# Layer 3's dense products in float32r parts, its edge weights spread by TensorE, the top parts of layers 2 and 3 by ScalarE

## The chip, the cores and the metric

The kernel runs on one core of one Trainium2 chip. The metric is the device time of one execution in microseconds (us); the table further down gives the runs of the kernel before. Engines are named as in the profile: PE is TensorE (PEld its weight loads), DVE is VectorE, ACT is ScalarE, POOL is GpSimd, and SP is the queue that issues most of the transfers.

## What is computed

Three graph layers over 100,000 nodes and 25,000 edges, each followed by a batch norm, behind a layer norm and in front of a residual sum:

```python
def _graph_conv(x, src, dst, ew, Wrel, brel, Wroot, n):
    agg = jax.ops.segment_sum(ew[:, None] * x[src], dst, num_segments=n)
    return agg @ Wrel + brel + x @ Wroot
...
h = jnp.maximum(_layernorm(x, axis=-1), 0.0)
xn = _bn(h, g0, be0)
h = _bn(relu(_gcn_conv(xn, src, dst, edge_weight, W1, b1, n)), g1, be1)
h = _bn(relu(_graph_conv(h, src, dst, edge_weight, Wrel2, brel2, Wroot2, n)), g2, be2)
h = _bn(relu(_graph_conv(h, src, dst, edge_weight, Wrel3, brel3, Wroot3, n)), g3, be3)
return x + h
```

Layer 2 has 256 channels in and out, layer 3 has 256 in and 128 out. All data is float32.

## The kernel before

Channels lie on the partitions. The kernel runs in phases: setup, norm, layer 1, layer 2, layer 3, output. In layers 2 and 3 every node goes through the dense product `x @ Wroot` as if it had no edge (98 tiles of 1,024 nodes, `dense_layer`), and the nodes that are the end of an edge are computed once more with their sums (49 chunks of 512 edges, `edge_layer`); the output phase puts the second over the first. The scale of the batch norm before a layer is folded into that layer's weights by `fold`, at the end of the phase before.

**Order.** `side_by_side` puts the two streams of a phase on all engines. On each engine `pipeline` walks through turns. A turn holds one dense tile, every second turn also one edge chunk ahead of it, so two dense tiles (call them A and B) stand back to back between two chunks. Each step of a stream has a lag in tiles or chunks, which says how many turns after its load it stands on its engine; engines run in order, and the only ties between them are the waits. `late` lets the first eight tiles pass at half rate.

**Dense layer.** A tile has `per` units: one unit is one 128x512 block of the output (channel half m, column half c). In layer 2 `per` is 4, in layer 3 it is 2. PE writes unit u into PSUM bank u % 2, ACT takes it out with a Relu (L1035), DVE takes its statistics (L1046), SP stores the tile (L993). So PE can begin unit u only when the Relu of unit u - 2 is done, across the border between tiles as well. In layer 2 (`split`) the product is made of float32r matmuls: DVE makes `top` (the tile rounded to float32r, L1065) and `rest` (what is left, L1067), and six matmuls make one unit: three terms for each of two channel blocks (L1023). In layer 3 the same line multiplies plain float32, two blocks for one unit. `top` and `rest` have two tiles' room, so the parts of a tile wait for the products of the tile two before. SP's load of a tile (L989) waits until the products of the tile four before are done.

**Edge layer.** For one chunk in layer 3: POOL gathers rows (L1175), PE turns them (L1203) and adds the product of the sources (L1208), ACT takes out two Relus (L1320) and makes two affine copies (L1327), DVE multiplies those by the edge weights (L1283) and scans them into sums (L1295), PE multiplies masks, nodes and sums (L1235, L1240), ACT takes the Relu (L1352), DVE the statistics (L1300). The weights of the edges come as a row that the transfer repeats on all 128 partitions (`ed_coef`, L1136).

Of the kernel before, what the change touches and what calls it, by code (L numbers as in the profile page):

```python
# [23 lines left out]
FP = mybir.dt.float32  # L24
FR = mybir.dt.float32r
# [6 lines left out]
P = 128  # L32
# [159 lines left out]
def build(nc, x, src, dst, ew, prm, out):  # L192
# [47 lines left out]
    with keep:  # L240
# [5 lines left out]
        zero_row = sb("zero_row", [P, 2 * TC])  # L246
# [4 lines left out]
        wparts = [sb(f"wroot2_{n}", [C, 2, H1], FR) for n in ("top", "rest")]  # L251
# [10 lines left out]
        inv_c = sb("inv_deg_src_cols", [P, ET])  # L262
        rounds_first = sb("rounds_first", [1, 2, EI], I32)
        rounds_norm = sb("rounds_norm", [1, 3, EI], I32)
        ones = sb("ones", [P, 128])
# [3 lines left out]
        moments = sb("moments0", [C, TC])  # L269
# [7 lines left out]
        wroot[2], wfold[1] = front_sb("wroot2", [C, 2, H1]), front_sb("w1_fold", [C, 1, H1])  # L277
        mval = front_sb("map_values", [P, ET, 2])
        src_c = front_sb("src_cols", [P, ET], I32)
        ew_c = front_sb("weight_cols", [P, ET])  # L280
# [8 lines left out]
        with Phase(nc, "setup") as ph:  # L289
# [16 lines left out]
            above, count = ph.sb("above", [1, EI, DI - 1]), ph.sb("rounds", [1, 5, EI])  # L306
            pst, pst2, pst3, pst4 = ph.pb("ps", 1), ph.pb("ps2", 1), ph.pb("ps3", 1), ph.pb("ps4", 5)
# [661 lines left out]
        def dense_layer(ph, n, kb, mb, h_in, h_out, ps):  # L969
# [7 lines left out]
            spl = ph.slots("dn_split", NS)  # L977
            split = n == 2
            ahead = late + split
            hi = ph.sb("dn_hi", [C, NS, kb, W])  # L980
            if split:
                top, rest = (ph.sb(f"dn_{x}", [C, 2, kb, W], FR) for x in ("top", "rest"))
            ho = ph.sb("dn_ho", [C, NS, mb, W])

            def sync(sp):
                def load(i, j):
                    wait_use(sp, mm[j], i - 1, per)
                    k = i * NS + j
                    sp.dma_start(hi[:, j, :, :], h_in[k]).then_inc(got[j], 16)  # L989

                def store(i, j):
                    wait_use(sp, rl[j], i, per)
                    sp.dma_start(h_out[i * NS + j], ho[:, j, :, :]).then_inc(sto[j], 16)  # L993

                def end():
                    for j in range(NS):
                        sp.wait_ge(sto[j], 16 * uses(NS, j))

                return NS, [(late, load), (ahead + 3, store)], end

            def tensor(pe):
                def products(i, j):
                    wait_use(pe, got[j], i, 16)
                    if split:
                        wait_use(pe, spl[j], i, 2 * kb * CH)
                    for u in range(per):
                        m, c = divmod(u, CH)

                        if u >= 2:
                            wait_use(pe, rl[j], i, per, u - 1)  # L1010
                        else:
                            i1, j1 = before(i, j, 1, NS)
                            wait_use(pe, rl[j1], i1, per, per - 1 + u)
                        o = ps[:, u % 2, 0:CW]
                        mc, cc = slice(m * C, (m + 1) * C), slice(c * CW, (c + 1) * CW)
                        terms = [(wf[:, k, mc], hi[:, j, k, cc]) for k in range(kb)]
                        if split:

                            w_top, w_rest = wparts
                            terms = [(a[:, k, mc], b[:, k, cc]) for k in range(kb) for a, b in  # L1020
                                     ((w_top, top[:, j % 2]), (w_top, rest[:, j % 2]), (w_rest, top[:, j % 2]))]
                        for t, (a, b) in enumerate(terms):
                            ins = pe.matmul(o, a, b, start=t == 0, stop=t == len(terms) - 1)  # L1023
                        ins.then_inc(mm[j], 1)

                return NS, [(ahead, products)], None

            def scalar(act):
                def relu(i, j):
                    wait_use(act, sto[j], i - 1, 16)  # L1030
                    wait_use(act, st[j], i - 1, per)
                    for u in range(per):
                        m, c = divmod(u, CH)
# [4 lines left out]
                return NS, [(ahead, relu)], None  # L1038

            def vector(dve):  # L1040
# [11 lines left out]
                return NS, [(ahead + 1, statistics)], end  # L1052

            def vector_split(dve):
                def parts(i, j):


                    wait_use(dve, got[j], i, 16)
                    i2, j2 = before(i, j, 2, NS)
                    wait_use(dve, mm[j2], i2, per)  # L1060
                    for u in range(kb * CH):
                        k, c = divmod(u, CH)
                        cc = slice(c * CW, (c + 1) * CW)
                        x_u, top_u = hi[:, j, k, cc], top[:, j % 2, k, cc]
# [4 lines left out]
                return NS, [(late, parts)], None  # L1069

            work = dict(sync=sync, tensor=tensor, scalar=scalar, vector=vector, late=late)
            return (dict(vector=vector_split, late=late), work) if split else work


        def edge_layer(ph, n, ps, slots):
# [17 lines left out]
            gate_l = ph.sem("ed_gate_load")  # L1093
# [6 lines left out]
            cf = ph.sb("ed_coef", [C, slots, CW])  # L1100
# [19 lines left out]
            BS, BD, BT, BG = 3, 5, 7, 2  # L1120

            def sync(sp):
# [57 lines left out]
            def tensor(pe):  # L1180
# [77 lines left out]

                stages = [(l_dst, table(0))] if n < 3 else []
                stages += [(l_dst, dst)]  # L1260
                stages += [(l_dst, table(1))] if n == 2 else []
# [5 lines left out]
            def vector(dve):  # L1267
# [11 lines left out]
                def sums(i, j):  # L1279
                    wait_use(dve, in_b[j], i, 32)  # L1280
# [20 lines left out]

                stages = [(l_dst, statistics)]
                stages += [(l_turn, source_z)] if n == 2 else []
# [60 lines left out]
        def fold(ph, n, blocks, groups, weight, folded, b_in, b_out, ps=None):  # L1364
# [25 lines left out]
            def vector(dve):  # L1390
# [50 lines left out]
                if n == 1:  # L1441
                    w_top, w_rest = wparts
# [142 lines left out]
        with Phase(nc, "l2") as ph:  # L1585
            ps = ph.pb("ps", 8)

            splitting, dense = dense_layer(ph, 2, 2, 2, h1, h2, ps)
            side_by_side(ph, DI, [splitting, edge_layer(ph, 2, ps, ES), dense],
# [30 lines left out]
```

## Time and profile before

| what | us |
|---|---|
| median of three runs (3767.93 to 3781.3) | 3773.61 |
| the profiled execution | 3772.99 |
| its span, first to last instruction | 3771.2 |
| layer 2, from its first load to its last statistics | 1338.8 to 2446.5 |
| layer 3, likewise | 2472.9 to 3233.8 |
| output | 3251.7 to 3771.2 |

Times in the trace are microseconds from the start of the span. The page's busy shares are means over phases with different limits, so the phases are read one by one. Matmul records overlap, since their ends are modelled; the distance between the starts of two records tells what one costs.

### The profile page before, as it was taken

The page shows a single profiled execution, that of the slowest core. Times are in us where ns is not written, and L with a number is a line of the kernel's source. Part 1 is how long each engine was busy: PE and PEld are TensorE (multiplying, and loading weights), DVE is VectorE, ACT ScalarE, POOL GpSimd, SP SyncE. Part 2 cuts the span into 40 slices and gives each one's busy share as a digit, 9 for nine tenths or more (in the row PEclk, how much of TensorE's full clock was granted, in tenths as well). Part 3 has the DMA queues.
Part 4 walks back from the last instruction along what each step waited for, and adds up shares of the span by engine and source line. Part 5 has one row for each costly group of instructions (what it writes and reads, how often), then busy time and mean ns, then how long its engine had stood idle before and what let it go on. Part 6 is the DMA issues. An engine that isn't in the chain of part 4 may idle for free. (4 is left out here: it accounts for less than half of the span.)

```text
span 3771.2 us, 48909 instructions
## 1 busy us (share of the span) xinstructions
PE 3055.5 (81%) x11465; PEld 1843.7 (49%) x11465; DVE 2404.1 (64%) x5337; ACT 1854.7 (49%) x3090; POOL 1328.4 (35%) x1194
## 2 busy tenths in 40 slices
PE   3565658899889869999999999969999999554543
PEld 3455534444444446666666666534444444333332
DVE  6576647787677868888888888734444444433332
ACT  4586736666666525555555555423443444233331
POOL 1444545554455222111211211023322231067475
PEclk9787879999999979999999999989999999655555
DMA  6586658888888779999999999779999999799997
GB/s 202 199 278 229 219 169 292 293 313 296 277 302 315 280 214 339 339 345 342 339 337 347 337 337 349 261 237 346 358 356 351 357 356 354 280 368 362 377 361 235
DMA packets 351688, 1154.88 MB, mean 306 GB/s; under 512 B 56409, under 2 KB 104050, under 8 KB 301442
## 3 DMA queue, kind: packets, MB, share of 16 engines
q1 hardware_dynamic: 285168, 1075.40, 76.5%
q0 software_dynamic: 62656, 77.70, 11.1%
q10 hardware_dynamic: 3794, 1.03, 0.1%
q8 instruction: 21, 0.34, 0.0%
q14 instruction: 49, 0.40, 0.0%
HBM read 638.65 MB, written 515.28 MB: 306 GB/s over the span
## 5 line engine op out<-in xcount | busy, mean ns | idle before, releaser
L1175 POOL DMA_INDIRECT l_ed_gathered<-agg_rows,pos_cols x392 | 412.4, 1052 | 1492.6 <-PE l_ps L1187 733.8
L1035 ACT ACTIVATE l_dn_ho<-l_ps,bias_fold 128x512 f32<-128x512 f32 x588 | 405.0, 689 | 492.4 <-PE l_ps L1023 437.7
L685 PE MATMUL l_ps<-l_dn_columns,w_fold 128*128 128x512 f32 x784 | 395.2, 629 | 58.7 <-ACT l_dn_ho L720 53.7
L1046 DVE BATCH_NORM_STATS2 bn_stats_all<-l_dn_ho 128x512 f32 (+1 forms) x588 | 370.9, 680 | 90.1 <-ACT l_dn_ho L1035 84.6
L1526 POOL DMA_INDIRECT out<-out_rows_dst,out_cols x196 | 305.2, 1557 | 284.2 <-DMA out<-out_od_ot 183.8
L609 PE MATMUL norm_ln_ps<-norm_ln_ho 128*128 128x130 f32 x1568 | 249.5, 320 | 181.2 <-issue 94.3
L1023 PE MATMUL l_ps<-l_dn_hi,wroot_fold 128*128 128x512 f32 x784 | 349.6, 598 | 18.1 <-DMA l_dn_hi<-h_dense 18.1
L597 ACT ACTIVATE norm_ln_ho<-norm_ln_x,norm_ln_nbias,norm_ln_rstd 128x128 f32<-128x128 f32 x784 | 305.5, 490 | 104.4 <-DVE norm_ln_nbias L550 102.8
L1547 PE MATMUL out_ps<-ident,out_od_hi 128*128 128x128 f32 x784 | 191.8, 425 | 188.5 <-ACT out_od_hi L1535 181.9
L1023 PE MATMUL l_ps<-l_dn_top,wroot_top 128*128 128x512 f32 x784 | 329.3, 420 | 17.9 <-DVE l_dn_rest L1067 17.4
L609 PEld LDWEIGHTS norm_ln_ps<-norm_ln_ho 128*128 128x128 f32 x1568 | 228.7, 228 | 202.0 <-issue 105.7
L798 POOL DMA_INDIRECT l_ed_src_rows<-h_rows,src_cols x196 | 213.6, 1090 | 320.2 <-PE l_ps L880 254.9
L1300 DVE BATCH_NORM_STATS2 bn_stats_all<-l_ed_ho 128x512 f32 (+1 forms) x147 | 97.0, 687 | 337.0 <-ACT l_ed_ho L1352 336.9
L1023 PE MATMUL l_ps<-l_dn_rest,wroot_top 128*128 128x512 f32 x784 | 309.8, 395 | 0.0
L1023 PE MATMUL l_ps<-l_dn_top,wroot_rest 128*128 128x512 f32 x784 | 306.3, 391 | 0.0
L720 ACT ACTIVATE l_dn_ho<-l_ps,bias_fold 128x512 f32<-128x512 f32 x392 | 262.3, 694 | 79.8 <-PE l_ps L685 49.2
L1240 PE MATMUL l_ps<-l_ed_hd,wroot_fold 128*128 128x512 f32 x588 | 291.6, 618 | 0.0
L639 POOL DMA_INDIRECT h_rows<-map_values,out_cols x196 | 190.1, 970 | 276.8 <-issue 213.9
L1067 DVE TENSOR_TENSOR l_dn_rest<-l_dn_hi,l_dn_top 128x512 fp32r<-128x512 f32 x392 | 271.7, 693 | 13.4
L1563 DVE TENSOR_TENSOR out_od_ot<-out_ps,out_od_xt 128x512 f32<-128x512 f32 x196 | 135.5, 692 | 226.4 <-PE out_ps L1547 218.2
L1547 PEld LDWEIGHTS out_ps<-ident,out_od_hi 128*128 128x128 f32 x784 | 153.0, 222 | 227.6 <-ACT out_od_hi L1535 166.0
L685 PEld LDWEIGHTS l_ps<-l_dn_columns,w_fold 128*128 128x128 f32 x784 | 137.5, 196 | 240.9 <-ACT l_dn_ho L720 147.3
(215 smaller groups left out, 5437.1 us busy)
## 6 DMA issues: line engine op xcount, KB each, us to landing
h_dense<-l_dn_ho SPq DMA_DIRECT2D x196, 1024.0 KB, 10.9
l_dn_hi<-h_dense SPq DMA_DIRECT2D x196, 1024.0 KB, 10.9
l_dn_rows<-h_rows SPq DMA_DIRECT2D x98, 520.0 KB
h_rows<-norm_ln_ho SPq DMA_DIRECT2D x97, 520.0 KB
h_dst<-l_ed_ho SPq DMA_DIRECT2D x98, 512.0 KB
l_ed_hd<-h_dst SPq DMA_DIRECT2D x98, 512.0 KB
h_dense<-l_dn_ho SPq DMA_DIRECT2D x98, 512.0 KB, 8.7
out_od_hi<-h_dense SPq DMA_DIRECT2D x98, 512.0 KB
```

Source lines behind the costliest of these rows:

```text
L597: ins = act.activation(ho[:, j, g, 0:C], xt[:, j, g, :], ACT.Relu, bias=nb[:, j, g:g + 1], scale=rs[:, j, g:g + 1])
L609: ins = pe.matmul(ps[:, 0, 0:TC], ho[0:rows, j, g, 0:C], ho[0:rows, j, g, :], start=first and g == 0, stop=final and g == G - 1, skip_grou ...
L685: pe.matmul(ps[:, 2 + u % 2, 0:CW], wfold[1][:, 0, m * C:(m + 1) * C], hc[:, j % 2, c * CW:(c + 1) * CW], start=True, stop=True).then_inc( ...
L720: act.activation(ho[:, j, m, c * CW:(c + 1) * CW], ps[:, 2 + u % 2, 0:CW], ACT.Relu, bias=bfold[1][:, m:m + 1]).then_inc(rl[j], 1)
L1023: ins = pe.matmul(o, a, b, start=t == 0, stop=t == len(terms) - 1)
L1035: act.activation(ho[:, j, m, c * CW:(c + 1) * CW], ps[:, u % 2, 0:CW], ACT.Relu, bias=bf[:, m:m + 1]).then_inc(rl[j], 1)
L1046: dve.bn_stats(stats[:, m, (i * NS + j) * CH + c, :], ho[:, j, m, c * CW:(c + 1) * CW]).then_inc(st[j], 1)
L1067: dve.tensor_tensor(rest[:, j % 2, k, cc], x_u, top_u.bitcast(FP), ALU.subtract).then_inc(spl[j], 1)
L1175: pool.indirect_dma_start(tg[:, j, g, :], None, tab[n - 1][:, :], bass.IndirectOffsetOnAxis(ap=pos_c[:, t:t + 1], axis=0)).then_inc(gat[j] ...
L1240: ins = pe.matmul(o, a, b, start=False, stop=t == len(terms) - 1, skip_group_check=n == 2)
L1526: pool.indirect_dma_start(out[:, :], bass.IndirectOffsetOnAxis(ap=out_c[0:rows, t:t + 1], axis=0), rows_dst[0:rows, t, :], None, compute_o ...
L1547: ins = pe.transpose(ps[0:P, bank0 + (j % 2) * banks + b, g * C:(g + 1) * C], hi[:, j, e:e + P], ident[:, :])
```

## The change

Layer 3's dense layer becomes a split one as well, with parts of its own folded weights (`fold` makes them at the end of layer 2, as it did for layer 2 at the end of layer 1). The `top` parts are made by ACT now, in both layers, two copies of 128x512 behind each of the last two Relus of a tile; DVE makes the `rest` parts only, behind the statistics. The dense lag grows: from 9 to 11 turns in layer 2, from 8 to 11 in layer 3 (`ahead`). SP's load waits for the rests of the tile four before. In layer 3 the repeated row of weights goes: DVE copies the chunk's four columns of weights (L1334 in the new file), PE spreads them with four transposes into bank 2 or 7 (`BW`, new L1281), and DVE multiplies out of PSUM. Some buffers of the setup and of the norm now live in those phases only.

```diff
-            spl = ph.slots("dn_split", NS)
-            split = n == 2
-            ahead = late + split
+            tp, spl = ph.slots("dn_top", NS), ph.slots("dn_rest", NS)
+            split = True
+            ahead = late + 3 * split
...
                 def load(i, j):
-                    wait_use(sp, mm[j], i - 1, per)
+                    if split:
+                        wait_use(sp, spl[j], i - 1, kb * CH)
+                    else:
+                        wait_use(sp, mm[j], i - 1, per)
...
+                def tops(c):
+                    def cast(i, j):
+                        if c == 0:
+                            wait_use(act, got[j], i, 16)
+                        i2, j2 = before(i, j, 2, NS)
+                        wait_use(act, mm[j2], i2, per, per - CH + c + 1)
+                        for k in range(kb):
+                            cc = slice(c * CW, (c + 1) * CW)
+                            act.activation(top[:, j % 2, k, cc], hi[:, j, k, cc], ACT.Copy).then_inc(tp[j], 1)
...
+                stages = []
+                for u in range(per):
+                    stages.append((ahead, relu(u)))
+                    if split and u >= per - CH:
+                        stages.append((late + 1, tops(u - per + CH)))
...
-                        dve.tensor_copy(top_u, x_u).then_inc(spl[j], 1)
-                        wait_use(dve, spl[j], i, 2 * kb * CH, 2 * u + 1)
-                        dve.tensor_tensor(rest[:, j % 2, k, cc], x_u, top_u.bitcast(FP), ALU.subtract).then_inc(spl[j], 1)
+                    for c in range(CH):
+                        wait_use(dve, mm[j2], i2, per, per - CH + c + 1)
+                        for k in range(kb):
+                            cc = slice(c * CW, (c + 1) * CW)
+                            wait_use(dve, tp[j], i, kb * CH, c * kb + k + 1)
+                            dve.tensor_tensor(rest[:, j % 2, k, cc], hi[:, j, k, cc], top[:, j % 2, k, cc].bitcast(FP), ALU.subtract).then_inc(spl[j], 1)
...
-                    sp.dma_start(cf[:, j, :], line(r_ew, k)).then_inc(in_b[j], 16)
+                    if n == 2:
+                        sp.dma_start(cf[:, j, :], line(r_ew, k)).then_inc(in_b[j], 16)
...
+                def spread(i, j):
+                    wait_use(pe, msg[j], i - 1, kb)
+                    wait_use(pe, cwc[j], i)
+                    for g in range(EG):
+                        ins = pe.transpose(ps[:, BW[j], g * P:(g + 1) * P], cw[:, j, g:g + 1].broadcast_to([P, C]), ident[:, :])
+                    ins.then_inc(spr[j], 1)
...
-                        dve.tensor_tensor(xa[:, j, k, :], xa[:, j, k, :], cf[:, j, :], ALU.mult).then_inc(msg[j], 1)
+                        weight = cf[:, j, :] if n == 2 else ps[:, BW[j], 0:CW]
+                        dve.tensor_tensor(xa[:, j, k, :], xa[:, j, k, :], weight, ALU.mult).then_inc(msg[j], 1)
...
-                if n == 1:
-                    w_top, w_rest = wparts
+                if n in (1, 2):
+                    w_top, w_rest = wparts[n + 1]
```

**ACT in layer 3**, from one chunk's Relu to the next, before (L1352 the chunk's Relu, L1320 and L1327 its sources, L1035 the dense Relus of A and B):

```order
L1352 ACTIVATE l_ed_ho<-l_ps,bias_fold 128x512
L1320 ACTIVATE l_ed_ho_src<-l_ps,bias_fold 128x512 x2
L1327 ACTIVATE l_ed_xa<-l_ed_ho_src,bn_shift,bn_scale 128x512 x2
L1035 ACTIVATE l_dn_ho<-l_ps,bias_fold 128x512 x4
L1352 ACTIVATE l_ed_ho<-l_ps,bias_fold 128x512
```

and in the changed kernel (L1387, L1355, L1362 and L1039 are the same steps, L1052 the new copies):

```order
L1387 ACTIVATE l_ed_ho<-l_ps,bias_fold 128x512
L1355 ACTIVATE l_ed_ho_src<-l_ps,bias_fold 128x512 x2
L1362 ACTIVATE l_ed_xa<-l_ed_ho_src,bn_shift,bn_scale 128x512 x2
L1039 ACTIVATE l_dn_ho<-l_ps,bias_fold 128x512
L1052 ACTIVATE l_dn_top<-l_dn_hi 128x512 x2
L1039 ACTIVATE l_dn_ho<-l_ps,bias_fold 128x512
L1052 ACTIVATE l_dn_top<-l_dn_hi 128x512 x2
L1039 ACTIVATE l_dn_ho<-l_ps,bias_fold 128x512
L1052 ACTIVATE l_dn_top<-l_dn_hi 128x512 x2
L1039 ACTIVATE l_dn_ho<-l_ps,bias_fold 128x512
L1052 ACTIVATE l_dn_top<-l_dn_hi 128x512 x2
```

Two copies now stand behind each of the four dense Relus. In layer 2 a tile has four Relus, and the copies stand behind its third and fourth.

**PE in layer 3**, one chunk and the first dense products behind it, before:

```order
L1235 MATMUL l_ps<-l_ed_mask,ones_row 128x512
L1240 MATMUL l_ps<-l_ed_hd,wroot_fold 128x512 x2
L1240 MATMUL l_ps<-l_ed_sum,wrel 128x512 x2
L1203 MATMUL l_ps<-ident,l_ed_gathered 128x128 x4
L1208 MATMUL l_ps<-l_ed_hs,wroot_fold 128x512 x2
L1203 MATMUL l_ps<-ident,l_ed_gathered 128x128 x4
L1208 MATMUL l_ps<-l_ed_hs,wroot_fold 128x512 x2
L1023 MATMUL l_ps<-l_dn_hi,wroot_fold 128x512 x8
```

and in the changed kernel (L1281 the spread; the dense part shown is half of one unit):

```order
L1253 MATMUL l_ps<-l_ed_mask,ones_row 128x512
L1258 MATMUL l_ps<-l_ed_hd,wroot_fold 128x512 x2
L1258 MATMUL l_ps<-l_ed_sum,wrel 128x512 x2
L1281 MATMUL l_ps<-ident,l_ed_weight_cols 128x128 x4
L1221 MATMUL l_ps<-ident,l_ed_gathered 128x128 x4
L1226 MATMUL l_ps<-l_ed_hs,wroot_fold 128x512 x2
L1221 MATMUL l_ps<-ident,l_ed_gathered 128x128 x4
L1226 MATMUL l_ps<-l_ed_hs,wroot_fold 128x512 x2
L1025 MATMUL l_ps<-l_dn_top,wroot_top 128x512
L1025 MATMUL l_ps<-l_dn_rest,wroot_top 128x512
L1025 MATMUL l_ps<-l_dn_top,wroot_rest 128x512
```

Four transposes come in ahead of the sources, and the eight float32 products of A and B become 24 of float32r.

**SP at the start of layer 2**, before (`l_ed_hs` and `l_ed_inv` are what the first chunk's sources need):

```order
L989 DMA l_dn_hi<-h_dense 128x2048 x3
L993 DMA h_dense<-l_dn_ho 128x2048
L1126 DMA l_ed_hs<-h_src 128x512
L1128 DMA l_ed_inv<-row_inv_deg_src 128x512
L989 DMA l_dn_hi<-h_dense 128x2048
```

and in the changed kernel:

```order
L992 DMA l_dn_hi<-h_dense 128x2048 x3
L1143 DMA l_ed_hs<-h_src 128x512
L1145 DMA l_ed_inv<-row_inv_deg_src 128x512
L992 DMA l_dn_hi<-h_dense 128x2048
L996 DMA h_dense<-l_dn_ho 128x2048
```

The first store, which waits for the Relus of the first tile, now stands behind the first chunk's loads. Layer 3's start moves in the same way.

## Rows read from the trace of the kernel before

**Rows 1.** By stretch: busy us of PE, PEld, DVE, ACT, POOL; clock; DMA share, GB/s

```profile
1900.00:2100.00 200.00, 200.00 (x745) 128.56 (x744) 174.46 (x291) 107.64 (x166) 40.42 (x38) 1.00 0.95 338
2800.00:3000.00 200.00, 200.00 (x546) 90.87 (x545) 89.69 (x119) 80.19 (x118) 56.59 (x52) 1.00 1.00 353
```

**Rows 2.** Waits of PE at the starts of layers 2 and 3: us, times, longest

```profile
PE l_ps L1023 <- DVE l_dn_rest L1067: 17.4, 1, 17.4
PE l_ps L1187 <- DVE l_ed_hs L1277: 9.9, 2, 5.7
...
PE l_ps L1023 <- DMA l_dn_hi<-h_dense: 17.0, 3, 10.5
```

**Rows 3.** Timeline, layer 3: start, duration, engine, line, count, [idle before]; one period

```profile
2805.50 7.03 PE L1023 MATMUL l_ps<-l_dn_hi,wroot_fold 128*128 128x512 f32 x16
...
2805.70 0.69 ACT L1320 ACTIVATE l_ed_ho_src<-l_ps,bias_fold 128x512 f32<-128x512 f32 x1 [1.47 <-PE l_ps L1208]
...
2806.29 1.51 ACT L1327 ACTIVATE l_ed_xa<-l_ed_ho_src,bn_shift,bn_scale 128x512 f32<-128x512 f32 x2
...
2807.70 0.67 ACT L1035 ACTIVATE l_dn_ho<-l_ps,bias_fold 128x512 f32<-128x512 f32 x1
...
2812.47 0.39 PE L1235 MATMUL l_ps<-l_ed_mask,ones_row 1*128 1x512 bf16 x1
...
2816.52 0.69 ACT L1352 ACTIVATE l_ed_ho<-l_ps,bias_fold 128x512 f32<-128x512 f32 x1 [3.26 <-PE l_ps L1240]
...
2820.63 7.03 PE L1023 MATMUL l_ps<-l_dn_hi,wroot_fold 128*128 128x512 f32 x16
```

**Rows 4.** Timeline, layer 2: Relus of A and B, products, one period of L1219

```profile
1901.37 3.60 PE L1219 MATMUL l_ps<-l_ed_sum,wrel 128*128 128x512 f32 x8
...
1905.04 0.39 PE L1023 MATMUL l_ps<-l_dn_rest,wroot_top 128*128 128x512 f32 x1
...
1906.40 0.69 ACT L1035 ACTIVATE l_dn_ho<-l_ps,bias_fold 128x512 f32<-128x512 f32 x1 [0.79 <-PE l_ps L1023]
...
1909.14 0.69 ACT L1035 ACTIVATE l_dn_ho<-l_ps,bias_fold 128x512 f32<-128x512 f32 x1 [0.68 <-PE l_ps L1023]
...
1911.97 0.69 ACT L1035 ACTIVATE l_dn_ho<-l_ps,bias_fold 128x512 f32<-128x512 f32 x1 [0.76 <-PE l_ps L1023]
...
1913.06 0.39 PE L1023 MATMUL l_ps<-l_dn_top,wroot_top 128*128 128x512 f32 x1
...
1923.30 1.02 PE L1219 MATMUL l_ps<-l_ed_sum,wrel 128*128 128x512 f32 x2
```

**Rows 5.** DMA summary of 2600 to 3100, layer 3

```profile
DMA packets 49349, 178.50 MB, mean 357 GB/s; under 512 B 6916, under 2 KB 11173, under 8 KB 40794
```

**Rows 6.** Timeline, layer 1: a spread, and PE waiting for a Relu

```profile
902.11 0.60 PE L845 MATMUL l_ps<-ident,l_ed_coef 128*128 128x128 f32 x4
...
902.55 1.88 PE L685 MATMUL l_ps<-l_dn_columns,w_fold 128*128 128x512 f32 x4
902.81 0.78 ACT L895 ACTIVATE l_ed_dst<-l_ps,bn_shift,bn_scale 128x512 f32<-128x512 f32 x1
...
903.47 0.60 ACT L708 ACTIVATE l_dn_columns<-l_ps 128x512 f32<-128x512 f32 x1
903.95 1.28 ACT L720 ACTIVATE l_dn_ho<-l_ps,bias_fold 128x512 f32<-128x512 f32 x2
904.70 0.30 PEld L685 LDWEIGHTS l_ps<-l_dn_columns,w_fold 128*128 128x128 f32 x2 [1.10 <-ACT l_dn_ho L720]
```

**Rows 7.** Groups by line: busy us, mean ns of one, idle before

```profile
L1067 DVE TENSOR_TENSOR l_dn_rest<-l_dn_hi,l_dn_top 128x512 fp32r<-128x512 f32 x392 | 271.7, 693 | 13.4
L1065 DVE CAST l_dn_top<-l_dn_hi 128x512 fp32r<-128x512 f32 x392 | 165.0, 421 | 78.0 <-PE l_ps L1023 71.9 <-DMA l_dn_hi<-h_dense 6.0
```

**Rows 8.** Layer 1's fold in the timeline: the parts of layer 2's weights

```profile
1328.97 0.43 DVE L1443 CAST wroot_top<-wroot_fold 128x512 fp32r<-128x512 f32 x1
1329.44 0.69 DVE L1444 TENSOR_TENSOR wroot_rest<-wroot_fold,wroot_top 128x512 fp32r<-128x512 f32 x1
```

More of the change, by code:

```diff
@@ L250, in build @@
         wfold = [None, None, sb("wroot2_fold", [C, 2, H1]), sb("wroot3_fold", [C, 2, C])]
-        wparts = [sb(f"wroot2_{n}", [C, 2, H1], FR) for n in ("top", "rest")]
+        wparts = [None, None] + [[sb(f"wroot{n}_{part}", [C, 2, k * C], FR) for part in ("top", "rest")] for n, k in ((2, 2), (3, 1))]
         bias = [None] + [sb(f"bias{n}", [C, k]) for n, k in ((1, 2), (2, 2), (3, 1))]
@@ L262, in build @@
         inv_c = sb("inv_deg_src_cols", [P, ET])
+        ew_c = sb("weight_cols", [P, ET])
         rounds_first = sb("rounds_first", [1, 2, EI], I32)
         rounds_norm = sb("rounds_norm", [1, 3, EI], I32)
-        ones = sb("ones", [P, 128])
         zeros_c = sb("zeros_c", [128, 1])
@@ L306, in build @@
             above, count = ph.sb("above", [1, EI, DI - 1]), ph.sb("rounds", [1, 5, EI])
+            ones, zero_row = ph.sb("ones", [P, 128]), ph.sb("zero_row", [P, 2 * TC])
             pst, pst2, pst3, pst4 = ph.pb("ps", 1), ph.pb("ps2", 1), ph.pb("ps3", 1), ph.pb("ps4", 5)
@@ L1028, in scalar, with relu, evict @@
             def scalar(act):
[L1029 to L1033, printed above, removed]
+                def relu(u):
+                    m, c = divmod(u, CH)
+                    def evict(i, j):
+                        if u == 0:
+                            wait_use(act, sto[j], i - 1, 16)
+                            wait_use(act, st[j], i - 1, per)
                         wait_use(act, mm[j], i, per, u + 1)
@@ L1050, in end, with rests @@
                         dve.wait_ge(st[j], per * uses(NS, j))
[L1052 to L1058, printed above, removed]
+                def rests(i, j):
                     i2, j2 = before(i, j, 2, NS)
[L1060 to L1064, printed above, removed]
-                        dve.tensor_copy(top_u, x_u).then_inc(spl[j], 1)
-                        wait_use(dve, spl[j], i, 2 * kb * CH, 2 * u + 1)
-                        dve.tensor_tensor(rest[:, j % 2, k, cc], x_u, top_u.bitcast(FP), ALU.subtract).then_inc(spl[j], 1)
-                return NS, [(late, parts)], None
+                    for c in range(CH):
[4 more added lines that the diff above has]
+                            dve.tensor_tensor(rest[:, j % 2, k, cc], hi[:, j, k, cc], top[:, j % 2, k, cc].bitcast(FP), ALU.subtract).then_inc(spl[j], 1)
+                return NS, [(ahead + 1, statistics)] + ([(late + 1, rests)] if split else []), end
             work = dict(sync=sync, tensor=tensor, scalar=scalar, vector=vector, late=late)
-            return (dict(vector=vector_split, late=late), work) if split else work
+            return work
         def edge_layer(ph, n, ps, slots):
@@ L1300, in statistics, with weights @@
                         dve.bn_stats(stats[:, m, NT * CH + i * slots + j, :], ho_d[:, j, m, :]).then_inc(st_d[j], 1)
+                def weights(i, j):
+                    wait_use(dve, spr[j], i - 1)
+                    dve.sem_inc(gate_w, 1)
+                    dve.tensor_copy(cw[:, j, :], ew_c[:, bass.ds((i * slots + j) * EG, EG)]).then_inc(cwc[j], 1)
                 stages = [(l_dst, statistics)]
+                stages += [(0, weights)] if n == 3 else []
                 stages += [(l_turn, source_z)] if n == 2 else []
@@ L1586, in build @@
             ps = ph.pb("ps", 8)
-            splitting, dense = dense_layer(ph, 2, 2, 2, h1, h2, ps)
-            side_by_side(ph, DI, [splitting, edge_layer(ph, 2, ps, ES), dense],
+            side_by_side(ph, DI, [edge_layer(ph, 2, ps, ES), dense_layer(ph, 2, 2, 2, h1, h2, ps)],
                          last=fold(ph, 2, 2, BN, wroot[3], wfold[3], bias[3], bfold[3], ps))
```

25 lines of the change are left out of this document (15 added, 10 removed).

## The prediction, as put on record

> **What bounds the kernel now.** I read the busy time by stretch first, since the page's shares mix phases. Inside layers 2 and 3 PE is busy in all 200 of 200 us, at a granted clock of 1.00 [rows 1]; the waits of PE show none in either steady part, only some at the starts of the two layers [rows 2]. So PE's own work is the bound, one pair of dense tiles (A, B) and one chunk after the other. In layer 3 that period is 2820.63 - 2805.50 = 15.13 us [rows 3], in layer 2, from one chunk's L1219 to the next, 1923.30 - 1901.37 = 21.93 [rows 4]. The transfers are close behind: a share of 0.95 in layer 2 and 1.00 in layer 3, at 353 GB/s [rows 1] and 357 [rows 5]. DVE has 174 of 200 us in layer 2, ACT 108; in layer 3 the two have 90 and 80 [rows 1]. Two things follow: work taken from DVE in layer 2 gains nothing by itself, and work added to ACT costs nothing until PE has to wait for a Relu. The timeline of one pair is therefore the view that decides, and I time everything from the first dense product of a pair.
>
> **Layer 3, PE's work.** In float32 one product is two instructions; the 16 for A and B run from 2805.50 to the mask at 2812.47, 6.97 us, 0.43 each and 0.1 of border [rows 3]. A float32r unit of six takes 1.37 us (third Relu minus first, halved: 1909.14 - 1906.40 [rows 4]), so A and B take 4 x 1.37 = 5.48 and the same border, 5.57: a gain of 1.40 per pair. The spread is four transposes, 902.55 - 902.11 = 0.44 us for the same operation in layer 1 [rows 6]. Without waits the period would be 15.13 - 1.40 + 0.44 = 14.17.
>
> **What one copy costs on ACT.** No row shows a copy from SBUF to SBUF without scale and bias. From below: a copy out of PSUM, with a Relu behind it, holds ACT for 903.95 - 903.47 = 0.48 us [rows 6]. From above: two affine copies from SBUF hold it from 2806.29 to the Relu at 2807.70, 0.705 each [rows 3]. The affine copy out of PSUM holds it 903.47 - 902.81 = 0.66 [rows 6], so reading SBUF adds 0.045, and I take 0.48 + 0.045 = 0.525; it is the nearer end by kind, a copy. A Relu holds ACT 2806.29 - 2805.70 = 0.59 [rows 3], I use 0.60; its result is ready after 0.69.
>
> For this price the Trainium skill ("ScalarE: Activation LUTs", section "What ACT_TABLE_LOAD costs") gives 186 ns and 0.833 ns per element without pointer operands, of which 93 ns overlap: as an estimate 0.52 us for 512 elements, with which the sum would be about 1 us lower; no row shows that copy yet, but the affine ones agree with it (two pointer operands of 93 ns each on top make 0.705 of 0.52).
>
> **Layer 3, the wait that ACT adds.** ACT ends the chunk's two affine copies and begins A's first Relu at 2807.70 - 2805.50 = 2.20 [rows 3]. That does not move with PE's products, because those Relus and copies follow the sources. It ends at 2.89. PE starts again some 0.17 after a Relu's end: 0.06 to the weight load (903.95 + 0.69 to 904.70 [rows 6]) and about 0.1 more, as the second of its two loads begins. So B's first unit, which needs that bank, begins at 3.06; PE could have begun it at 2 x 1.37 = 2.74. Behind A's first Relu stand two copies now, so A's second Relu begins at 2.20 + 0.60 + 1.05 = 3.85, ends at 4.54, and B's second unit begins at 4.71 where 3.06 + 1.37 = 4.43 was possible. In all PE waits 0.32 + 0.28 = 0.60 us per pair, and the period is 14.77. The rest of ACT has room: its last copy goes out near 8.8, and the chunk's Relu, 2816.52 - 2812.47 = 4.05 behind the mask [rows 3], is due at 6.18 + 4.05 = 10.2. Per period ACT has 80.19 / 200 x 15.13 = 6.1 us now [rows 1] and 10.3 then.
>
> Eight of the 98 tiles pass alone at half rate, so 45 pairs wait: -1.40 x 49 + 0.44 x 49 + 0.60 x 45 = -68.6 + 21.6 + 27.0 = **-20.0 us**.
>
> **Layer 2.** PE's work stays. From the first product (1905.04 less one product of 0.23, 1904.81 [rows 4]) A's third Relu begins at 4.33, two copies follow, the fourth begins at 4.33 + 1.65 = 5.98 (its sum is there at 5.71) and ends at 6.67; B's second unit may begin at 6.84 and is due at 6.86: no wait, by a hair. Behind the fourth stand two more copies, so B's first Relu begins at 7.63 instead of 1911.97 - 1904.81 = 7.16, ends at 8.32, and B's third unit begins at 8.49 where 1913.06 - 1904.81 = 8.25 was its place [rows 4]: 0.24, say 0.25 us. 45 pairs: **+11 us**. ACT goes from 11.8 us of 21.93 [rows 1] to 16.0 of 22.2.
>
> **What is hidden.** DVE loses 392 casts in layer 2, which nobody waited for [rows 7], and gains 392 rests in layer 3, 8 x 0.69 = 5.5 us per pair [rows 7], and some 0.2 for the columns: 6.8 [rows 1] + 5.7 = 12.5 of 14.8. The rests wait for ACT's copies, and the chunk's statistics and sums queue behind them; the sums are used a round later, so a delay of some us there costs nothing. The copies wait for the tile's load, ahead of Relus that PE needs; SP may load a tile when the rests of the tile four before are done, two tiles earlier than its products, so this comes no later than now. The spread waits for columns made one round earlier, ahead of the sources. The repeated row of weights leaves the queue, 128 x 512 x 4 bytes = 0.26 MB of 178.5 MB / 33.05 periods = 5.40 MB per period [rows 5], which leaves 5.14 MB, 348 GB/s at 14.77 us. DVE's multiplication out of PSUM, as layer 1 has it, and the moved buffers I take at nothing: no engine that bounds a phase waits for them in its own round.
>
> **Starts and ends.** In layer 2 SP issues the first store, which waits for the first tile's Relus, ahead of the first chunk's loads; PE then waits 9.9 us in two goes for what DVE makes of them [rows 2]. With the longer lag the loads go first, and top and rest of the first tile are made side by side, so the 17.4 us of the first wait shrink by one or two. I take -8 (0 to -13). In layer 2 the dense tiles now end last, and the statistics end sooner behind PE: -2. In layer 3 of 17.0 us the first 10.5 stay, the others (6.5) may go: -5 (0 to -7). At its end six tiles run without a chunk, where ACT needs 3.3 us per tile and PE 2.74: +1.5. The fold makes parts of half of layer 2's size: half of 0.43 + 0.69 and two short gaps [rows 8], **+0.7**.
>
> **Sum.** Layer 3: -20.0 - 5 + 1.5 = -23.5. Layer 2: +11 - 8 - 2 = +1. Fold +0.7. In all -22 on the profiled execution's 3773.0, which stands 0.6 below the median: **3751 us**.
>
> **Bounds of the sum.** Every 0.1 us of a copy moves the four ahead of B's first Relu in layer 2 and the two in layer 3. At 0.48 the waits are 0.08 and 0.51: 3740. At 0.705 they are 0.98 (0.34 of it at B's second unit) and 0.96: +33 and +16, 3800. Without gains at the starts: 3764. With the larger ones on top of the cheap copy: 3733.
>
> **Rivals.** *ACT becomes the bound* (slower). If a copy costs what the affine copy does, 0.705, PE waits nearly 1 us per pair in both layers and the time is 3800; it turns slower than before from about 0.61 on. For it: it is the only step of ACT that reads SBUF in these layers. Against: it carries scale and bias, and a Relu with a bias alone already holds ACT 0.59 - 0.48 = 0.11 longer than a copy without. The same page of the Trainium skill, in "Rules for kernel authors", would leave plain elementwise work to VectorE. In this kernel that rule speaks for the old place of the casts: 0.42 us on DVE, with nobody waiting [rows 7], and in layer 2 the move buys nothing. I give it 15 in 100.
>
> *PE does not wait.* If Relus and copies pack closer than their records show, PE's work alone gives 14.17 in layer 3, but then the transfers bind: 5.14 MB at 357 GB/s [rows 5] is 14.38. Layer 3: -0.75 x 49 - 3.5 = -40; layer 2: -10; with the fold 3724. For it: nothing waits in layer 3 now. Against: ACT's chain from the chunk into A's first Relu has no gap already. 12 in 100.
>
> *The starts give nothing back* and the rest is as summed: 3764, within 0.3% of before. For it: the first tiles come at half rate, the transfers fill the same queue, and PE starts at the low clock either way. 23 in 100.
>
> **How the numbers follow.** The forecast has the remaining 50 in 100. 0.3% (11 us) is about what a measurement of this kernel can tell from no change. Faster by more: 12 for the second rival and 46 of the forecast's 50, 58. Slower by more: 15 and 3 from the forecast with a dear copy, 18. Between: 24. The range takes in the forecast, the third rival and half of the way to the first: 3730 to 3790.
>
> **What would show it.** Period of layer 3 near 14.8 and of layer 2 near 22.2; PE waits for the dense Relu, at about 0.3 twice per pair in layer 3 and once in layer 2; copies of 0.6 us about 0.52 apart; A's first Relu in layer 3 still 2.2 behind the first product; 348 GB/s; PE's 9.9 us at layer 2's start gone. A first Relu that slips later than 2.2, copies near 0.7, or rests that PE waits for would make the forecast wrong.

## The result, and the profile after

The changed kernel takes 3817.49 us in the median of ten runs (3793.84 to 3826.24), the kernel before 3771.21: a ratio of 1.0104, with a 95% interval of 1.0071 to 1.0136 (the ratio is estimated from all of these runs; the quotient of the two medians is 1.0123). Faster was forecast, slower came, outside the range. The profiled execution, at 3794.7, is one of the quicker ones; its span is 3792.9.

Start with the two steady stretches of [rows 1], in the same columns.

```profile
1900.00:2100.00 200.00, 200.00 (x741) 126.79 (x740) 142.44 (x219) 140.11 (x234) 37.05 (x36) 1.00 0.95 337
2800.00:3000.00 200.00, 199.51 (x720) 117.31 (x719) 158.42 (x245) 137.42 (x236) 55.60 (x56) 1.00 1.00 347
```

PE is still full, DVE and ACT have room. Nothing here says slower. Nor do the periods, beyond what was forecast. In the timeline of layer 3, two mask products (L1253, the old L1235) and the first units of A and B with ACT's Relus (L1039) and copies (L1052), which answer to [rows 3]:

```profile
2799.59 0.80 PE L1025 MATMUL l_ps<-l_dn_top,wroot_top 128*128 128x512 f32 x1
...
2800.22 0.39 PE L1025 MATMUL l_ps<-l_dn_rest,wroot_top 128*128 128x512 f32 x1
...
2802.19 0.68 ACT L1039 ACTIVATE l_dn_ho<-l_ps,bias_fold 128x512 f32<-128x512 f32 x1
...
2802.76 1.15 ACT L1052 ACTIVATE l_dn_top<-l_dn_hi 128x512 fp32r<-128x512 f32 x2
...
2802.92 0.51 PE L1025 MATMUL l_ps<-l_dn_top,wroot_top 128*128 128x512 f32 x1
...
2803.81 0.68 ACT L1039 ACTIVATE l_dn_ho<-l_ps,bias_fold 128x512 f32<-128x512 f32 x1
...
2804.38 1.15 ACT L1052 ACTIVATE l_dn_top<-l_dn_hi 128x512 fp32r<-128x512 f32 x2
...
2804.54 0.50 PE L1025 MATMUL l_ps<-l_dn_top,wroot_top 128*128 128x512 f32 x1
...
2850.32 0.39 PE L1253 MATMUL l_ps<-l_ed_mask,ones_row 1*128 1x512 bf16 x1
...
2865.07 0.38 PE L1253 MATMUL l_ps<-l_ed_mask,ones_row 1*128 1x512 bf16 x1
```

The period is 14.75 us (14.77 was forecast), in layer 2 it is 22.21 (22.2). Two copies take ACT from 2802.76 to 2803.81, 0.525 each, the price that was taken. B's second unit begins 1.62 behind its first (1.53 in about half of the pairs), where its work is 1.37. The record of A's first product overlaps the product ahead of it; counted as the prediction did in layer 2, from the second product less 0.23, A begins at 2799.99 and its first Relu stands 2.20 behind that, as forecast.

So the loss lies outside the undisturbed periods. The marks that cut the layers are the fold's first products in front of layers 2 and 3 and the first output product; first the kernel before, then the changed one:

```profile
1328.22 1.87 PE L1466 MATMUL l_ps<-bn_shift,wroot 128*128 128x1 f32 x8 [10.98 <-DVE bn_shift L1434]
...
2465.25 1.01 PE L1466 MATMUL l_ps<-bn_shift,wroot 128*128 128x1 f32 x4 [22.30 <-DVE bn_shift L1434]
...
3257.72 1.97 PE L1547 MATMUL out_ps<-ident,out_od_hi 128*128 128x128 f32 x8 [25.52 <-ACT out_od_hi L1535]
```

```profile
1337.92 1.86 PE L1501 MATMUL l_ps<-bn_shift,wroot 128*128 128x1 f32 x8 [10.99 <-DVE bn_shift L1469]
...
2494.89 1.01 PE L1501 MATMUL l_ps<-bn_shift,wroot 128*128 128x1 f32 x4 [20.36 <-DVE bn_shift L1469]
...
3278.66 1.97 PE L1582 MATMUL out_ps<-ident,out_od_hi 128*128 128x128 f32 x8 [24.60 <-ACT out_od_hi L1570]
```

Up to layer 2's mark: +9.7 us. Layer 2: 1137.0 to 1157.0, +19.9 (+1 was forecast). Layer 3: 792.5 to 783.8, -8.7 (-23.5). Output: +0.8. Together 21.7, the difference of the spans. The first term belongs to code in which the change only moves buffers, and it varies by itself: over the fourteen traces of this study that mark lies between 1315.7 and 1343.4, and the changed kernel alone had it at 1337.9 and at 1315.7. A single span therefore proves little here, and the layers have to be read one by one.

What PE waits for in these layers now, in us, times, longest:

```profile
PE l_ps L1501 <- DVE bn_shift L1469: 31.4, 2, 20.4
PE l_ps L1205 <- DMA l_ed_gathered<-agg_rows,pos_cols: 20.8, 1, 20.8
PE l_ps L1253 <- DMA l_ed_mask<-row_neg_edge: 18.7, 9, 4.8
PE l_ps L1221 <- DMA l_ed_gathered<-agg_rows,pos_cols: 11.7, 1, 11.7
PE l_ps L1281 <- DVE l_ed_weight_cols L1334: 6.8, 1, 6.8
```

The third row is as good as new: before, PE waited 0.8 us there in all. The row names the mask, but the wait is for two loads: SP issues the chunk's nodes (`l_ed_hd`, 512 KB) and right behind them the mask (1 KB), both count on one semaphore, and PE waits for both (`wait_use(pe, in_c[j], i, 32)`). The view names the one that was issued last; which of the two landed last it does not show. Where the text says "mask" from here on, it means this pair. It is late because it is issued late. One chunk of layer 2, SP's two issues and PE's first product with the mask, in the kernel before and in the changed one:

```profile
2111.48 0.33 SPq L1141 DMA_DIRECT2D l_ed_hd<-h_dst  x1
...
2112.00 0.25 SPq L1142 DMA_DIRECT2D l_ed_mask<-row_neg_edge  x1
...
2135.68 0.39 PE L1235 MATMUL l_ps<-l_ed_mask,ones_row 1*128 1x512 bf16 x1
```

```profile
2246.18 0.69 SPq L1159 DMA_DIRECT2D l_ed_hd<-h_dst  x1
...
2247.05 0.25 SPq L1160 DMA_DIRECT2D l_ed_mask<-row_neg_edge  x1
...
2259.96 0.38 PE L1253 MATMUL l_ps<-l_ed_mask,ones_row 1*128 1x512 bf16 x1 [2.55 <-DMA l_ed_mask<-row_neg_edge]
```

The mask's issue stood 23.7 us ahead of its product before; now it is 12.9, with 2.55 of them waited, since the pair takes that long to land among the other transfers. Over the chunks away from the ends the median of this lead falls from 23.6 to about 16 us in layer 2 and from 14.4 to 10.6 in layer 3. SP's own waits between 1400 and 2440 tell why, the kernel before and then the changed one:

```profile
SPq L1146 <- ACT l_ed_ho_src L1320: 379.4, 44, 10.3
SPq L989 <- PE l_ps L1023: 164.3, 43, 5.1
```

```profile
SPq L992 <- DVE l_dn_rest L1082: 493.6, 43, 17.2
SPq L1164 <- ACT l_ed_ho_src L1355: 78.1, 34, 7.9
```

Before, SP waited longest for the Relus of the chunk's sources, whose store it issues after the chunk's loads. The dense load waited for products; now it waits for the rests, that wait is the longest one, and everything that SP issues for the next chunk stands behind it.

### The profile page after: what moved, and what is told of

Read it like the earlier page. It is cut to its first block and busy times, and to the rows that moved or that the text cites. A ratio compares the mean times of both kernels' runs of the same rounds, so it can differ in the third digit from the quotient of the medians.

```text
span 3792.9 us, 51442 instructions
## 1 busy us (share of the span) xinstructions
PE 3049.2 (80%) x12053; PEld 1928.6 (51%) x12053; DVE 2476.6 (65%) x5388; ACT 2230.3 (59%) x3874; POOL 1316.2 (35%) x1194
## 5 line engine op out<-in xcount | busy, mean ns | idle before, releaser
L1193 POOL DMA_INDIRECT l_ed_gathered<-agg_rows,pos_cols x392 | 404.2, 1031 | 1506.6 <-PE l_ps L1205 738.3
L1082 DVE TENSOR_TENSOR l_dn_rest<-l_dn_hi,l_dn_top 128x512 fp32r<-128x512 f32 x784 | 493.1, 687 | 144.9 <-ACT l_dn_top L1052 87.3
L1025 PE MATMUL l_ps<-l_dn_top,wroot_top 128*128 128x512 f32 x1176 | 518.8, 441 | 5.3 <-issue 3.7
L1039 ACT ACTIVATE l_dn_ho<-l_ps,bias_fold 128x512 f32<-128x512 f32 x588 | 402.5, 684 | 182.1 <-PE l_ps L1025 175.1
L1052 ACT ACTIVATE l_dn_top<-l_dn_hi 128x512 fp32r<-128x512 f32 x784 | 448.8, 626 | 59.3 <-DMA l_dn_hi<-h_dense 59.3
L1025 PE MATMUL l_ps<-l_dn_top,wroot_rest 128*128 128x512 f32 x1176 | 465.5, 396 | 0.0
L1025 PE MATMUL l_ps<-l_dn_rest,wroot_top 128*128 128x512 f32 x1176 | 465.5, 396 | 0.0
L1025 PEld LDWEIGHTS l_ps<-l_dn_top,wroot_top 128*128 128x128 f32 x1176 | 221.9, 189 | 118.4 <-issue 45.0
```

The source lines that it names most:

```text
L1052: act.activation(top[:, j % 2, k, cc], hi[:, j, k, cc], ACT.Copy).then_inc(tp[j], 1)
L1082: dve.tensor_tensor(rest[:, j % 2, k, cc], hi[:, j, k, cc], top[:, j % 2, k, cc].bitcast(FP), ALU.subtract).then_inc(spl[j], 1)
L1193: pool.indirect_dma_start(tg[:, j, g, :], None, tab[n - 1][:, :], bass.IndirectOffsetOnAxis(ap=pos_c[:, t:t + 1], axis=0)).then_inc(gat[j] ...
```

## Experiments

Theory P: SP reaches the chunk's loads too late, because its dense load waits for the rests. Rival Q: the DMA engines are full and the order of the issues does not matter. Rival V: layers in which the change adds no work vary. Where the stages are given, they are read off the same three marks in each trace.

| run | layer 2, us | layer 3, us | PE's waits for the mask in layers 2, 3, us | ratio to before (95%) |
|---|---|---|---|---|
| before | 1137.0 | 792.5 | 0.2, 0.6 | 1 |
| changed | 1157.0 | 783.8 | 10.3, 8.4 | 1.0104 (1.0071 to 1.0136) |
| after_again | 1173.9 | 782.9 | 21.5, 6.9 | one run |
| loads_early | 1145.0 | 773.8 | 4.7, 0 | 0.9998 (0.9972 to 1.0024) |
| l2_old | 1137.8 | 783.1 | 3.6, 8.5 | 1.0005 (0.9976 to 1.0034) |
| l2_only | 1190.6 | 793.1 | 35.3, 0.4 | 1.0149 (1.0097 to 1.0202) |
| l2_old_early | 1136.9 | 773.8 | 0, 1.0 | 0.9979 (0.9961 to 0.9998) |
| tops_last | 1137.0 | 768.5 | 0, 1.2 | 0.9937 (0.9916 to 0.9959) |
| l3_no_spread | 1137.6 | 761.9 | 1.5, 7.0 | 0.9950 (0.9934 to 0.9966) |
| l3_spread_only | 1137.0 | 809.0 | 1.9, 0 | 1.0052 (1.0033 to 1.0072) |
| no_spread_last | 1141.0 | 758.6 | 4.9, 8.6 | 0.9934 (0.9899 to 0.9969) |
| shifted | 1139.7 | 778.5 | 1.9, 30.7 | 0.9971 (0.9945 to 0.9997) |
| later | 1138.1 | 803.5 | 3.1, 42.0 | 1.0030 (1.0008 to 1.0051) |
| earlier_still | 1137.0 | 809.8 | 0.8, 2.4 | 1.0068 (1.0043 to 1.0093) |

**The changed kernel once more** (after_again).

> The changed kernel itself once more, for a second trace. Its profiled execution took 3794.7, the median of its ten runs is 3817.5, so some 23 us are in the average run and not in the trace at hand. Theory P (SP's loads now wait for the rests, a few us behind the products they used to wait for, so that the chunk's transfers are issued later and the mask of the edges lands late): this trace has more waits of PE for the mask than the 18.7 us of the first one, and the same period of 22.2 and 14.74 between them. Rival V (layers that the change does not touch vary): the waits for the mask stay near 19 us, and layer 1 ends elsewhere than at 1337 (kernel before: 1328).

3787.9 us. PE's waits for the mask in this trace:

```profile
PE l_ps L1253 <- DMA l_ed_mask<-row_neg_edge: 28.4, 17, 3.7
```

28.4 us against 18.7, at the same period; layer 2 takes 17 us more than in the first trace, and layer 1 ends 22 earlier. P and V both hold: the stalls vary, and so does layer 1.

**SP's order** (loads_early).

```diff
-                return NS, [(late, load), (ahead + 3, store)], end
+                return NS, [(late + 1, load), (ahead + 4, store)], end
```

> Only SP's order in the dense stream is moved by one turn: a tile is loaded one turn later in the program and stored one turn later, so that each chunk's loads stand one turn further ahead of the wait for the rests. Theory P: the time from the mask's issue to its product grows from 17 to about 28 us in layer 2 and from 10.6 to about 18 in layer 3, the waits for the mask go (18.7 us in the profiled execution, more in the average one): 3775 to 3785 profiled, median 20 to 35 us below the changed kernel's 3817, ratio to before 1.000 to 1.004. Rival Q (the transfers are late because the DMA engines are full; the order of the issues does not matter): mask waits stay, median 3810 to 3820.

The median is 3764.6 and the ratio 0.9998: by the ratios 1.06% of 3771, 40 us, are back with one line of SP's program, more than the 20 to 35 expected. The mask's lead is 26.5 and 18.4 us, and one wait for it is left, at layer 2's start:

```profile
PE l_ps L1253 <- DMA l_ed_mask<-row_neg_edge: 4.7, 1, 4.7
```

The line moves the dense store along with the load. SP's waits between 1400 and 2440 tell the two apart: the wait for the rests, 493.6 us in the changed kernel, is gone from that stretch, and the longest is again the one behind the chunk's loads. The wait for the dense store's Relus (L996), which is gone too, was 30.1 there.

```profile
SPq L1164 <- ACT l_ed_ho_src L1355: 511.1, 45, 14.3
```

P holds, Q falls.

**One layer at a time** (l2_old, l2_only). The first puts the old dense stream back in layer 2 (`dense_casts` is `dense_layer` of before); the second puts the new one into the kernel before, in layer 2 alone.

```diff
-            side_by_side(ph, DI, [edge_layer(ph, 2, ps, ES), dense_layer(ph, 2, 2, 2, h1, h2, ps)],
+            splitting, dense = dense_casts(ph, 2, 2, 2, h1, h2, ps)
+            side_by_side(ph, DI, [splitting, edge_layer(ph, 2, ps, ES), dense],
```

> Layer 2's dense stream as it was before (casts and rests by DVE, lag 9, SP's load behind the products); layer 3 as changed. The trace balance says layer 2 lost 19.9 us of the changed kernel's time from fold to fold (start -7.6, 45 periods +12, waits for the mask +6, end +9) and layer 3 won 8.7. Theory P: layer 2 takes 1137 us from fold to fold again, layer 3 keeps its 784 with its mask waits: profiled near 3775 (3765 without layer 1's 9.7), median 20 to 30 below the changed kernel. Rival V (layer 1 and the moved buffers carry the difference): only 5 us are regained.

> The kernel before with the new dense stream in layer 2 alone (tops by ACT, rests by DVE, lag 11, SP's load behind the rests); layer 3, the fold's parts and all buffers as before. Theory P: +20 us profiled, +20 to +35 in the median (3790 to 3805), a period of 22.2 in layer 2 with waits for the mask in its second half; layer 1 ends at 1328 if its 9.7 us belong to the moved buffers, anywhere from 1325 to 1340 if they vary from run to run. My recorded forecast for this part was +1 us.

Ratios of 1.0005 and 1.0149: layer 2 carries most of the loss; layer 3 loses less by the same wait, its 783.1 us here become 773.8 with the early order below. In l2_only PE waits for the mask 25 times:

```profile
PE l_ps L1357 <- DMA l_ed_mask<-row_neg_edge: 35.8, 25, 2.7
```

**Parts of layer 3** (l2_old_early, tops_last, l3_no_spread, l3_spread_only). The first joins l2_old and loads_early. The second puts both pairs of copies behind both Relus of a tile. The third takes the first and brings the repeated row back in place of the spread. The fourth has the spread with the dense products in float32, as before.

```diff
                 for u in range(per):
                     stages.append((ahead, relu(u)))
-                    if split and u >= per - CH:
-                        stages.append((late + 1, tops(u - per + CH)))
+                for c in range(CH):
+                    stages.append((late + 1, tops(c)))
```

```diff
-                stages += [(l_src, spread)] if n == 3 else []
...
-                        weight = cf[:, j, :] if n == 2 else ps[:, BW[j], 0:CW]
+                        weight = cf[:, j, :]
```

> Layer 2 as before the change, layer 3 as changed but with SP's dense loads and stores one turn later in its order. From the balance of the traces: layer 2 takes 1137.0 from fold to fold in the kernel before and 1137.8 in the run with layer 2's old stream; layer 3 takes 773.75 from fold to the first output product with the early chunk loads, against 792.5 before. Theory P: both add up, -18 us profiled beside the kernel before (layer 1, which ended between 1315.7 and 1343.4 in six traces, moves the span by itself), ratio 0.994 to 0.996, median about 3750. Rival Q (the gain of the early loads came from layer 1's luck or from layer 2 alone): ratio 0.998 to 1.001.

> As the run before it, with both pairs of copies behind both Relus of a tile in ACT's order in layer 3, so that no Relu that PE needs in this pair stands behind a copy. In the trace B's first unit begins 3.0 us behind A's first (2.74 is its work) and B's second 1.53 behind B's first (1.37 is its work). Theory P (PE's waits for these Relus are what is left over the bare 14.17): the second wait goes, period 14.72 to 14.56, 7 us less. Rival D (the transfers bind at a share of 1.01 and 348 GB/s): period stays at 14.7, the waits show up elsewhere.

> As the first of this set, but layer 3's weights come as the repeated row again, and the spread by PE is left out. PE's work per period is 14.72 - 0.44 = 14.28; the transfers are 5.40 MB. Rival D's form (transfers bind): 5.40 MB at 357 GB/s is 15.13, which is the period of the kernel before: layer 3 takes 790 again and the whole gain is gone. Theory PE (only PE binds): 14.3, layer 3 about 755, 18 us faster than with the spread.

> The kernel before with one part of the change alone: layer 3's weights spread by PE, its dense products still in float32 (the parts of layer 3's weights are still made in the fold). Theory PE: four transposes cost 0.44 us per period, 15.13 to 15.57, layer 3 from 792.5 to 813, ratio 1.005. Rival D (the transfers set the 15.13 and PE's share only looks full): the smaller load makes the period shorter or leaves it at 15.1.

The layers add up in l2_old_early, 1136.9 and 773.8, as P has it; its ratio, 0.9979, is nearer to 1 than the 0.994 to 0.996 expected and lies at the edge of what Q gave; layer 1 at 1334.3 in its trace makes up 6 us of that, the rest is open. Each period is the distance of two mask products; l2_old_early, then tops_last, l3_no_spread, l3_spread_only:

```profile
2816.16 0.39 PE L1359 MATMUL l_ps<-l_ed_mask,ones_row 1*128 1x512 bf16 x1
...
2830.88 0.39 PE L1359 MATMUL l_ps<-l_ed_mask,ones_row 1*128 1x512 bf16 x1
```

```profile
2815.51 0.38 PE L1359 MATMUL l_ps<-l_ed_mask,ones_row 1*128 1x512 bf16 x1
...
2830.03 0.38 PE L1359 MATMUL l_ps<-l_ed_mask,ones_row 1*128 1x512 bf16 x1
```

```profile
2797.81 0.38 PE L1358 MATMUL l_ps<-l_ed_mask,ones_row 1*128 1x512 bf16 x1
...
2812.09 0.39 PE L1358 MATMUL l_ps<-l_ed_mask,ones_row 1*128 1x512 bf16 x1
```

```profile
2802.80 0.39 PE L1359 MATMUL l_ps<-l_ed_mask,ones_row 1*128 1x512 bf16 x1
...
2818.36 0.39 PE L1359 MATMUL l_ps<-l_ed_mask,ones_row 1*128 1x512 bf16 x1
```

14.72; 14.52; 14.28; 15.56. The copies' place is worth 0.20, and the spread costs 0.43 to 0.44 whether it is taken away (14.72 to 14.28) or added (15.13 to 15.56). Rival D, that the transfers bind, falls with this summary of 2650 to 3050 in l3_no_spread, beside [rows 5]:

```profile
DMA packets 41584, 150.18 MB, mean 375 GB/s; under 512 B 5833, under 2 KB 9436, under 8 KB 34427
```

**Together, and SP's order in three places** (no_spread_last, later, earlier_still). The combination has layer 2 of before, no spread, the copies last and the early order. The other two change only SP's lags in layer 3: `late` and `ahead + 3` in later, as the change had them, `late + 2` and `ahead + 5` in earlier_still.

> What the runs so far favour, put together: layer 2 as before the change; layer 3 in float32r parts, SP's dense loads and stores one turn later in its order, the copies behind both Relus of a tile, and the weights by the repeated row instead of the spread. The copies' place was worth 0.20 us per period (14.72 to 14.52), the spread costs 0.43 (14.72 to 14.29). Theory PE: both add up, period 14.09, 383 GB/s, layer 3 about 757, ratio 0.989 to 0.993. Rival D (375 GB/s was near the limit of the transfers, as the mask's 7.0 us of waits in that run may say): period stays at 14.2 to 14.3, mask waits grow, ratio 0.994.

> The best combination so far (layer 2 as before; layer 3 in parts, no spread, copies behind both Relus) with SP's dense loads and stores put back to where the change has them, one turn earlier in SP's order, so that the chunk's loads stand behind the wait for the rests again. Theory P: the mask is issued some 10 us ahead of its product instead of 17, PE's waits for it grow from 8.6 to 25 or more, ratio 0.998 or above instead of 0.993. Rival B (with the mask's waits a matter of the transfers' rate alone, 374 GB/s): waits of about 9 us again, ratio 0.993.

> The same combination with SP's dense loads and stores one turn later still than in the best combination, so two turns later than in the change. Theory P: the mask's lead grows from 17 to about 23 us (a chunk's room comes free four turns ahead, which bounds it), the waits for it fall from 8.6 to below 3, period 14.09 throughout, ratio 0.990 to 0.993. Rival B: the waits stay near 9 or move to the dense tile's load, since SP issues that later now; ratio 0.993 to 0.997.

The ratio is 0.9934 with the early order, 1.0030 one turn the one way and 1.0068 one turn the other. Waits of no_spread_last in layer 3, then of later, then of earlier_still (PE's, and ACT's for the stores):

```profile
PE l_ps L1358 <- DMA l_ed_mask<-row_neg_edge: 8.6, 13, 1.6
```

```profile
PE l_ps L1358 <- DMA l_ed_mask<-row_neg_edge: 42.0, 28, 5.7
```

```profile
PE l_ps L1131 <- ACT l_dn_ho L1145: 42.2, 21, 4.6
...
ACT l_dn_ho L1145 <- DMA h_dense<-l_dn_ho: 202.3, 37, 8.1
```

In later the lead is 10.6 us and the mask costs 42. In earlier_still PE hardly waits for the mask, but the lead does not grow to the 23 us that were expected; it is 15.1. The dense store comes too late instead, ACT waits 202 us for room for its Relus, and PE waits for ACT. P's mechanism is shown by the first two runs, its number for the third missed. Between PE and D for no_spread_last the runs do not decide: undisturbed periods are 14.09, many are longer, and the interval covers both ratios.

**The start against the end** (shifted): no_spread_last with layer 3's dense stream one turn earlier.

```diff
-            ahead = late + 3 * split
+            ahead = late + 2 * split
...
-                    stages.append((late + 1, tops(c)))
+                    stages.append((late, tops(c)))
```

> As the other run of this set, with layer 3's dense stream one turn earlier against the chunks (parts at lag 8, products at 10, load at 8, store at 14). Theory M (a later dense stream moves work from the start of a layer to its end and wins nothing by itself): from the fold to the first mask 3 to 8 us longer, from the last mask to the first output product 3 to 6 us shorter, their sum within 3 us of the other run's. Rival S (the start's gain is real, as the recorded forecast counted it): the start longer by 3 to 8 and the end the same, so 3 to 8 us slower.

From the fold to the first mask 47.3 us instead of 40.0, from the last mask to the output 47.7 instead of 52.3: +2.7 in sum, as theory M has it. Neither theory expected the stretch between the two to grow by 17.3. PE's waits in layer 3 of shifted, against 8.6 us in no_spread_last:

```profile
PE l_ps L1358 <- DMA l_ed_mask<-row_neg_edge: 30.7, 21, 10.2
```

The lead's median there is 17.3 us, no less than the 17.1 of no_spread_last, so it does not explain these waits; why they come is open.

## Why the prediction was wrong

**PE's work and ACT's waits: right, within 0.16 us a step.** B's units in layer 3 begin 2.93 and 4.55 behind A's start (3.06 and 4.71 were forecast). Layer 3's period came at 14.74 (14.77), layer 2's at 22.21 (22.2), the spread at 0.43 (0.44). The wait behind ACT's copies in layer 2 is in the trace of the weight loads:

```profile
2253.91 0.19 PEld L1025 LDWEIGHTS l_ps<-l_dn_top,wroot_top 128*128 128x128 f32 x1 [0.25 <-ACT l_dn_ho L1039]
```

As the prediction had it, B's third unit waits 0.25 there. The longer periods cost layer 2 12.7 us (forecast +11); the shorter ones gave layer 3 0.39 each, 16 over the 41 between its seventh and its 48th chunk (forecast 0.36 each). ACT's copies took the 0.525 that was assumed; the Trainium skill ("ScalarE: Activation LUTs", section "What ACT_TABLE_LOAD costs") led to an estimate of 0.52, and the trace agrees.

**"What is hidden": the step that failed.** It said that SP may load a tile when the rests of the tile four before are done, "two tiles earlier than its products, so this comes no later than now". The tiles were counted and the turns were not. The lag of the products grew by two turns (three in layer 3) together with the change of the wait, and there is room for the parts of two tiles only, so the rests of a tile stand behind the products of the tile two before. In layer 2 the new wait hangs on products of the same turn as the old one, and behind them come a Relu, ACT's copies, DVE's statistics and the rests; in layer 3 it is a turn later still. The load itself could bear that: ACT's copies wait for a tile only twice in this trace, once at the start of each layer. What could not was what the step did not look at: the chunk's loads behind it in SP's order, whose lead shrank to about the time that they take to land (12.9 us in the chunk shown). In the changed kernel's two traces PE waits 18.7 and 28.4 us for them. One line of SP's order gave 40 us back (loads_early), and in the final combination one turn back costs 1% (later against no_spread_last). With that line the layers come at +8.0 and -18.7 us against the +1 and -23.5 of the forecast; what is left of the miss is at their starts and ends.

**"Starts and ends" failed too: -8 and -2 in layer 2 came as +1.7, -5 and +1.5 in layer 3 as +0.7.** Layer 2 needs 7.6 us less up to its fifth chunk, but 9.3 more behind its last; layer 3 6.5 less up to its seventh chunk, and 7.1 more from its 48th on. A later dense stream moves tiles from the start to the end (shifted moves them back: +7.3 and -4.6). Nor did PE wait less at layer 2's start: the 17.4 and 9.9 of [rows 2] became 20.8 for the first gather, 3.7 for DVE and 4.8 for a mask. The wait for the statistics at layer 2's end did shrink as said, 22.30 to 20.36.

**The rivals.** The one that ended slower had ACT as its cause, with dear copies; the copies cost what was forecast, so the slow end came by a mechanism that had no rival. With the casts moved to ACT, layer 2's period went from 21.93 to 22.21: the copies stand ahead of a Relu that PE needs, and one costs 0.525 on ACT where it cost 0.42 on DVE [rows 7]. The rule of the Trainium skill ("ScalarE: Activation LUTs", section "Rules for kernel authors"), which names relu, max, min, add and mul as work for VectorE, agrees with the trace here if a plain copy is counted with them. "PE does not wait" took 357 GB/s for the transfers' limit; l3_no_spread moved 375 at a period of 14.28. The DMA share shows no limit at all here: it reads 1.00 at 356 GB/s in the kernel before, 0.99 at 330 in l3_spread_only and 1.02 at 375. The Trainium skill ("Perfetto Trace Analysis", section "Roofline") says that a lone core can pull more than its share of 358 GB/s, up to some 435; 375 agrees with the first part, and no run here shows where the limit is.

**What stays open.** The median of the changed kernel lies 23 us above its first profiled execution. The two traces differ by 10 us of waits for the mask and 17 in layer 2, so runs with more stalls are likely the reason, but no trace of a run above 3800 of that very kernel was had.

## What to carry to other kernels

A wait in an in-order issue queue is paid by everything behind it: when a wait is moved to another event, compare the turn in which the old and the new event happen, and then the lead of each transfer issued behind it with the time that such a transfer takes to land. A stream that began later gave back at the end about what it won at the start (7.6 against 9.3 us, 6.5 against 7.1; 7.3 against 4.6 in shifted), so cost both ends together. And try the parts of a change apart: of this one float32r for layer 3 pays, while ACT's copies in layer 2 cost 0.28 us a period and the spread by PE 0.43 to 0.44; the combinations without these two reach 0.993 to 0.995. In the whole time the spread's price is not resolved: tops_last, which keeps it, has 0.9937.

## What was not expected of the hardware

A pair of loads, 512 KB and behind it 1 KB, waited for at its end, took 13.8 us from its first issue to use beside 319 GB/s of all transfers (2100 to 2300). The DMA share stays at 0.98 to 1.02 from 330 to 375 GB/s, so a share of 1.00 did not mean that no more would go. And layer 1, with the same instructions each time, ended anywhere between 1315.7 and 1343.4 us.
